# A branch hint at the top of every pass of the row loops

### What is the reference?

```python
# layer 0: group norm, layer norm, 8 heads of 32, a bias from x2d, sigmoid gate
x = x + L0(_gn(x))     # aff = q k^T per row; weights = softmax(aff + x2d @ x2d_w.T / sqrt(32)); (v weights) * gate @ final_w.T + final_b
# layer 1: group norm, 4 heads of 64, keys within 16 tokens of the query
x = x + L1(_gn(x))     # scores / sqrt(64), masked to |i - j| <= 16, softmax, @ w_out.T + b_out
```

### What does the change do?

The loop of `over_rows` is built by another call, on the same engine, with `hint_back_edge=True`. The first instruction of each pass is then a branch hint for the branch that closes the loop. It holds for both layers' loops and all five engines. The statistics stage (`over_chunks`) is left as it was, and nothing of the bodies changes.

```diff
@@ over_rows
     for m in range(-before, UNROLL):
         body(Row(None, m))
-    with eng.Fori(0, ROWS // UNROLL - 2) as i:
+    with eng.bass.Fori(0, ROWS // UNROLL - 2, engines=[eng.engine], hint_back_edge=True) as i:
         for k in range(UNROLL):
             body(Row(i, UNROLL + k))
```

### What did one profiled run look like?

How to read it: one execution, slowest core, us unless ns; L and a number is a source line. 1 busy time by engine, 2 the same in 40 slices (tenths; PEclk the granted TensorE clock), 3 DMA queues, 4 the chain that set the end, 5 groups by cost and what they waited for, 6 DMA issues and landing times.

```text
span 4008.6 us, 120698 instructions
## 1 busy us (share of the span) xinstructions
PE 3623.4 (90%) x36234; PEld 3067.0 (77%) x36234; DVE 3105.6 (77%) x11357; ACT 2594.9 (65%) x8615; POOL 2002.3 (50%) x3722
## 2 busy tenths in 40 slices
PE   4479989989899898998989989799999999999999
PEld 1167777777777777777777777688888888888887
DVE  4578888888888888888888888566666666667666
ACT  1067777777777777777777778355555555555554
POOL 0056666666666666666666666233333333333333
PEclk7689999999999999999999999899999999999999
DMA  9901111111111111111111111111111111111111
GB/s 356 355 30 44 48 40 48 48 40 48 40 48 48 40 48 40 48 48 40 48 40 48 46 41 38 32 48 47 47 47 42 47 47 47 47 45 44 47 47 43
DMA packets 189176, 239.59 MB, mean 60 GB/s; under 512 B 11824, under 2 KB 176176, under 8 KB 184752
## 3 DMA queue, kind: packets, MB, share of 16 engines
q1 hardware_dynamic: 184368, 204.17, 16.1%
q10 hardware_dynamic: 4608, 33.56, 2.2%
HBM read 170.57 MB, written 67.11 MB: 59 GB/s over the span
## 4 chain that ended last, share of the span: by engine, by line
PE 49%; DVE 19%; issue 16%; POOL 5%; ACT 5%; DMA 3%; DVEq 2%; ACTq 0%; SPq 0%; POOLq 0%
PE work L453 21%; PE work L462 7%; PE turn L493 6%; PE turn L601 5%; PE mix L614 4%; ACT prob L686 4%; DMA x_chunk<-xT 3%; PE score L480 3%; POOL prob L354 3%; PE score L584 3%; DVE prob L868 2%; DVE probT L879 2%; DVE att L999 2%; DVE kT L920 2%; DVE gstat L948 1%
## 5 line engine op out<-in xcount | busy, mean ns | idle before, releaser
L354 POOL TENSOR_SCALAR prob<-prob,row_inv 128x256 f32<-128x256 f32 x2048 | 1054.4, 533 | 807.9 <-DVE row_inv L874 799.7
L453 PE MATMUL work<-src,w 128*128 128x256 f32 x7680 | 1075.6, 289 | 39.8 <-DVE y_sb L856 29.4
L686 ACT ACTIVATE prob<-prob,row_min 128x256 f32<-128x256 f32 x2048 | 1023.4, 504 | 124.2 <-DVE row_min L868 124.1
L453 PEld LDWEIGHTS work<-src,w 128*128 128x128 f32 x7680 | 946.4, 189 | 161.7 <-issue 84.3
L868 DVE CUSTOM_DVE_ANT_0 prob<-score,neg_bias 128x256 f32<-128x256 f32 x2048 | 755.7, 420 | 130.0 <-PE score L480 86.3
L493 PE MATMUL turn<-ident,prob 128*128 128x128 f32 x4096 | 640.3, 280 | 135.1 <-DVE probT L879 130.0
L406 POOL TENSOR_SCALAR prob<-prob,row_inv 128x160 f32<-128x160 f32 x1024 | 390.7, 400 | 667.5 <-DVE row_inv L992 667.5
L748 ACT ACTIVATE prob<-prob,row_min 128x160 f32<-128x160 f32 x1024 | 426.6, 418 | 436.6 <-DVE row_min L971 436.6
L493 PEld LDWEIGHTS turn<-ident,prob 128*128 128x128 f32 x4096 | 471.5, 143 | 183.1 <-issue 108.3
L692 ACT COPY probT<-turn 128x512 f32<-128x512 f32 x512 | 299.4, 585 | 357.8 <-PE turn L493 357.8
L462 PE MATMUL work<-w,src 128*128 128x256 f32 x3072 | 456.9, 302 | 0.0
(11 more groups left out here) (86 smaller groups left out, 5242.2 us busy)
## 6 DMA issues: line engine op xcount, KB each, us to landing
pair_chunk<-pairT ACTq DMA_DIRECT2D x32, 1024.0 KB, 7.5
x_chunk<-xT SPq DMA_DIRECT2D x32, 1024.0 KB, 8.2
x_sb<-xT SPq DMA_DIRECT2D x128, 256.0 KB, 3.3
x_tok<-x_nat SPq DMA_DIRECT2D x128, 256.0 KB, 3.3
x1T<-y_sb SPq DMA_DIRECT2D x128, 256.0 KB, 2.2
x_sb<-x1T SPq DMA_DIRECT2D x128, 256.0 KB, 2.9
outT<-y_sb SPq DMA_DIRECT2D x128, 256.0 KB, 2.2
prob<-w_d SPq DMA_DIRECT2D x1, 1024.0 KB, 8.2
```

The costliest lines, as they stand in the source:

```text
L354: pool.tensor_scalar(prob[:, h, ib], prob[:, h, ib], row_inv[:, h, ib:ib + 1], 1.0, ALU.mult, ALU.mult).then_inc(norm_done[0], 1)
L453: ins = pe.matmul(out[:, cb], w[:, of_w, kb, cols + cb * P:cols + (cb + 1) * P], x[:, of_x, kb], start=n == 0, stop=n == len(terms) - 1)
L686: act.activation(prob[:, h, ib], prob[:, h, ib], ACT.Exp, bias=row_min[:, h, ib:ib + 1], scale=-1.0, accum_out=row_sum[:, h, ib:ib + 1]).t ...
```

### How long did it take before?

| what | value |
| --- | --- |
| median of three runs | 4012.89 us (4010.4 to 4018.56) |
| the profiled execution, and its span | 4010.42 us, 4008.6 us |
| PE busy | 3623.4 us (90%), 36234 instructions |
| PEld busy | 3067.0 us (77%) |
| DVE busy | 3105.6 us (77%), 11357 instructions |
| ACT busy | 2594.9 us (65%) |
| POOL busy | 2002.3 us (50%) |
| chain of waits by engine | PE 49%, DVE 19%, issue 16% |

### What was expected?

Layer 0's rows were taken as bound by a ring of engines, PE 90% busy and VectorE close behind, lengthened by stalls at back edges. Saving about 90 us over 29 back edges led to 3922 us, range 3875 to 3955.

### Did it help?

The kernel now needs 3.2% less time.

The changed kernel took 3883.57 us (median of four runs, 3881.62 to 3888.22) against 4012.28 us of the kernel before in the same runs: a ratio of 0.968, 95% interval 0.966 to 0.970.

The account below looks back on a forecast made before the run.

Parts of the forecast that it names:

- the first stall: Layer 0, VectorE's reciprocal opening a pass: unexplained idle time, 2.67 us each, 29 times; 2.58 us in the chain of waits.
- The unexplained idle time: Layer 0, ahead of VectorE's reciprocal: read as instructions fetched only after the branch, 2.67 us each, 77.5 us in all.
- A back edge costs 4.69 us of a row: Layer 0: a row takes 21.48 us with a taken branch, 16.79 us without; 136 us over 29 back edges.
- The first stall is saved: Layer 0: a hint lets instructions behind the branch be fetched ahead, which removes the 2.6 us.
- A part of the second stall stays: Layer 0, unexplained 1.24 us shortly behind the reciprocal: 2.7 to 3.5 us saved per back edge; all 136 us if it goes.
- The cost of the hints: Both layers' loops: 60 hints per engine, some 3 us; wrong direction at each loop's end, some 3 us per layer.
- The danger that hints make each engine fetch what it holds: Layer 1, branch free today: refetching costs 77 us; about 4090 us if layer 0 gains nothing; slower given 0.06.

### Why was the prediction right, and the step of it that failed?

The main cause of the measured outcome: without the hint, VectorE fetched five blocks of 128 instructions (8192 bytes each) for every taken back edge of layer 0, 145 in all, and stood still twice for them. Its body of 384 instructions lay across four such blocks. Four blocks stay loaded, and the fifth, which was fetched ahead and lies past the closing branch, pushed the head of the loop out. With the hint there is not one such packet in the loop. With the hint on VectorE's layer 0 loop alone the kernel took 3884.4 us, the time of the whole change (3883.6 us); with no hint at all and the loop's head put at the start of a fetch block it took 3880.2 us. So the gain is that the loop's instructions stay loaded. Per back edge it is 4.5 us, by an estimate from the lengths of passes with and without each piece: 2.6 us for the first stall, 1.1 us for the second, and 0.7 us for TensorE's clock, which fell to half behind the stalls.

**The unexplained idle time, 2.67 us ahead of the first operation of a pass, is the fetch after the branch: right.** Both idle pieces disappeared together with the packets, and with the loop's head in mid-block the first was there again 29 times, 79.2 us in all.

**A back edge costs 4.69 us of a row, 136 us over 29: right in size, but not made of the two stalls alone.** Layer 0 became shorter by 130.6 us, 4.50 us per back edge. The two idle pieces are 2.58 and 1.24 us. The rest is a term that the prediction did not have: behind each pair of stalls TensorE, idle for 3.0 to 3.8 us, went on at a granted clock of 0.50 for a stretch of 3.4 us, and one group of twelve products took 2.91 us instead of 1.65. This happened 29 times in the loop of layer 0 before and never after.

**The first stall is saved: right, and its share is now measured.** That a hint fetches the target ahead is seen with eight rows in the body: the head's packet starts 18.4 us ahead of the branch, and the reciprocal's wait of 2.67 us is gone. With the loop's head in the middle of a block and no hint only this stall is left, and the kernel took 3970.7 us, 87.1 us over the changed kernel, 3.0 us per back edge. That is more than the 2.73 us of idle time itself because the clock is in it: it fell behind 17 of the 29 back edges, and those passes took 70.56 us against 69.83 us for the others. A pass without stall or slow stretch takes 67.19 us, so the stall alone costs 2.6 us.

**A part of the second stall stays, so that 2.7 to 3.5 us of the 4.69 are saved: this step failed.** The sum of the prediction leaves 1.2 to 2 us per back edge standing; that term is the author's estimate, and no run shows it. In the changed kernel 4.50 us are saved, the second stall with the first. For this body nothing is fetched behind the branch, since 384 instructions and the hint fit in the four blocks that stay, as soon as no fifth is fetched past the branch. Without the second stall the kernel took 3970.7 us where it took 4014.1 us with it, 1.5 us per back edge: some 1.1 us for the stall and the rest for the clock, which fell 17 times instead of 29. So the 1.2 to 2 us that were left in as a cost measured nothing, and the time fell to 3883.6 us where 3922 us had been named as the likeliest. The 3922 us are also 4012.9 less 90 and leave out the cost of the hints that the prediction names, some 3 us for the instructions and some 3 us at the end of each of two loops; with these 9 us the sum would be 3932 us. A part of the second stall does stay with a longer body: with eight rows in VectorE's body, 752 instructions, the hint moved the head's fetch 18.4 us ahead of the branch, the second block still began at the branch and held the `att_sum` until 1.84 to 1.88 us behind its packet's start, and the kernel took 3898.6 us against 3927.8 us without the hint. The head's fetch ahead would explain the body that fits as well, though no run shows it by itself: if the hint puts the head in the place of the block past the branch, and the head is still loaded, nothing is fetched. What was missing was to ask whether the body fits, and the traffic of instructions by time answers that: five packets of 128 instructions per pass for a body of 384.

**The cost of the hints, some 3 us for the instructions and some 3 us at each loop's end: somewhat less.** A hint's own record on VectorE takes 0.04 us in the trace. In layer 1, where nothing was to be gained, a pass is 0.03 us longer, about 1 us in all. The row after the loop takes 12.61 us instead of 11.36, with TensorE idle for 1.18 us, since the block behind the loop came only once the loop had ended: its packet started 2.7 us ahead of the operation that waits. With the hint on VectorE's loop of layer 0 alone this wait of TensorE is gone. In layer 0 VectorE waits once for 2.03 us behind the end of its loop, with the hint on all loops and on this one alone, and not in the kernel before. The total of layer 1, 1480.5 us against 1476.9 us, shows nothing by itself, as it was 1474.6 to 1480.6 us in the kernels that have no hint there.

**The danger that hints make each engine fetch what it holds: it did not come.** In layer 1, where VectorE's body has 194 instructions, 195 with the hint, no packet was fetched at the back edges before or after.

A rival that the traces had left, that the added instruction merely moved the body against the blocks, was tested with a filler of two instructions in the hint's place: 4019.9 us, both stalls as before and 172 packets. Moving the body can help, though, if it is moved to the right place, as the run with the head at a block's start shows.

What stays loaded is read from these runs: 384 instructions in three blocks of 8192 bytes plus one block ahead stayed loaded (no packet in the loop, the head at a block's start), the same 384 across four blocks plus one ahead did not (145 packets). In the changed kernel the loop ran for 1976 us (from 344.3 to 2320.1 us) without one packet on VectorE's queue.

### What carries over to other kernels?

When the first operation of a pass waits for nothing that the profile shows, count the instructions of that engine's loop body and the instruction packets per pass. If body and one block ahead would fit but packets still come at every pass, hint that one loop or set its head at a block's start; either was worth 3.2 to 3.3% here. If the body is longer than what stays loaded, the hint hides the first stall (eight rows in the body: 3898.6 us with it, 3927.8 us without). The second is hidden when the head is well ahead of a block's end: 64 instructions hid it, 17 left 0.4 us and more. No run had both. On the loops whose bodies stay loaded anyway a hint only costs, here 0.03 us a pass and 1.2 us once: leave it out there. When such a stall is priced, look at TensorE's granted clock behind it too.

### What did the runs show of the hardware that was not expected?

- The fetch of instructions does not stop at an unhinted closing branch. It takes the block past the loop, and with four blocks held this one block throws out the head of a loop that would fit: 145 packets and 130 us in layer 0.
- A block of 8192 bytes takes about 2.4 us from one packet's start to the next right behind a back edge (2.4 to 2.75 us between starts). The first operation that waits for a block starts 1.7 to 2.1 us after the start of its packet. A block holds 21 to 24 us of work of this loop.
- TensorE's granted clock fell to 0.50 for 3.4 us behind idle times of 3.0 to 3.8 us at every back edge of layer 0 before, and behind 17 of 29 idle times of 1.8 to 2.6 us with the head in mid-block. One such stretch made a pass 0.7 us longer.
- Where a loop starts within a fetch block made up to 134 us of difference with the same instructions inside it: 3880.2 us at the block's start, 3970.7 us at its middle, and 4014.1 us where it happened to lie.
- TensorE, with 1519 records in its body of layer 0, showed no such stall at its back edges, before or after, and no instruction packet of 16384 bytes (q8) came in that loop's steady passes (in the kernel before none between those at 354.0 and 2448.6 us). VectorE's body of 752 was fetched again in every pass.
